# A two-layer graph network: layer 1's events over 244 ticks, and a block's stages in four ticks

### What does this kernel compute?

```python
h = jnp.maximum(_layernorm(x, axis=-1), 0.0)
def _layer(h, edge_feats, src, dst, deg, iso, Wn, Ws, Wi, num_nodes):
    msg = (h[src] + edge_feats) @ Wn.T
    agg = jax.ops.segment_sum(msg, dst, num_segments=num_nodes)
    agg = agg / jnp.maximum(deg, 1.0)[:, None]
    self_msg = jnp.where(iso[:, None], h @ Wi.T, h @ Ws.T)
    x = agg + self_msg
    return jnp.where(x >= 0, x, RRELU_SLOPE * x)
h = _layer(h, edge_feats, src, dst, deg, iso, Wn0, Ws0, Wi0, num_nodes)
h = _layer(h, edge_feats, src, dst, deg, iso, Wn1, Ws1, Wi1, num_nodes)
x = x + h
```

### What does the change do?

In layer 1 the events are spread over 244 ticks where they were spread over 270. The room that the plan gives to TensorE and VectorE in a tick when it places the stages is 26 and 30 in layer 1 (19 and 21 before). A stage of layer 1 has its first weighing one tick after its turning, its mean in the tick of its second weighing, and the three steps of its rows in one tick, the next one. Since several steps can now fall in one tick, the table of rows holds lists. Layer 0 is laid out as before.

```diff
-        span = 270 if layer else CHUNKS * dense + 20
+        span = 244 if layer else CHUNKS * dense + 20
...
-        pe.room, dve.room = 19, 21
+        pe.room, dve.room = (26, 30) if layer else (19, 21)
...
-            w = at + 1
+            w = at + 1 - layer
             for j in range(2):
                 w = pe.fit(w + 1, 7)
                 p.weigh_at[w] = (i, j)
-            p.mean_at[w + 1] = i
-            r = w + 2
+            p.mean_at[w + 1 - layer] = i
+            r = w + 2 - layer
             for step in range(3):
-                r = dve.fit(r + (step > 0), 6 if step < 2 else 9 if layer else 4)
-                p.rows_at[r] = (i, step)
+                r = dve.fit(r + (step > 0 and not layer), 6 if step < 2 else 9 if layer else 4)
+                p.rows_at.setdefault(r, []).append((i, step))
...
-                        if t in plan.rows_at and plan.rows_at[t][1] == 2:
-                            i = plan.rows_at[t][0]
+                        for i in [i for i, step in plan.rows_at.get(t, ()) if step == 2]:
                             store_block(plan.block0 + i)
...
-                        if t in plan.rows_at:
-                            i, step = plan.rows_at[t]
+                        for i, step in plan.rows_at.get(t, ()):
                             rows_out(layer, plan.block0 + i, plan.stages[i][1], step)
```

### What does the profiler show before the change?

The page is one execution under the profiler, slowest core; times in us unless marked ns, Lnnn a source line. Parts: engine busy times, 40 slices in busy tenths (PEclk is TensorE's granted clock), DMA queues, the critical chain, the costliest instruction groups (busy, mean ns, idle before and its releaser), DMA issues. The chain is left out here.

```text
span 1037.2 us, 24556 instructions
## 1 busy us (share of the span) xinstructions
PE 865.0 (83%) x8790; PEld 696.5 (67%) x8790; DVE 666.7 (64%) x2279; ACT 532.4 (51%) x535; POOL 647.4 (62%) x652
## 2 busy tenths in 40 slices
PE   2226889899796989879998994788899999999994
PEld 1113667678474766758766782676788888888883
DVE  5999788888787869779899777677212221222223
ACT  6911625454516344356362716825667666666641
POOL 2068777777777777767773004777777777766500
PEclk9997799999889889989999996898999999999997
DMA  6354868788869587799796233122566866866511
GB/s 170 127 158 125 250 199 246 223 247 242 239 173 277 163 238 208 209 258 262 204 274 179 76 113 111 48 84 62 152 196 178 237 205 176 234 189 170 172 37 36
DMA packets 230510, 185.32 MB, mean 179 GB/s; under 512 B 18994, under 2 KB 206962, under 8 KB 230388
## 3 DMA queue, kind: packets, MB, share of 16 engines
q1 hardware_dynamic: 206702, 138.54, 45.6%
q0 software_dynamic: 20480, 41.98, 14.7%
q10 hardware_dynamic: 3206, 3.20, 1.1%
HBM read 143.88 MB, written 39.77 MB: 177 GB/s over the span
## 5 line engine op out<-in xcount | busy, mean ns | idle before, releaser
L833 POOL DMA_INDIRECT rows_space<-h_rows,idx x640 | 641.6, 1002 | 338.4 <-issue 191.7
L1560 PE MATMUL p_all<-x_space,space 128*128 128x256 bf16 x4500 | 562.4, 277 | 18.9 <-ACT x_space L948 14.1
L1560 PEld LDWEIGHTS p_all<-x_space,space 128*128 128x128 bf16 x4500 | 446.6, 100 | 86.6 <-ACT x_space L948 20.2
L948 ACT ACTIVATE x_space<-space 128x2176 bf16<-128x2176 uint8 x180 | 348.9, 1976 | 38.2 <-PE p_all L1560 22.7
L1209 DVE TENSOR_TENSOR space<-space,p_all 128x238 f32 x516 | 203.2, 394 | 57.9 <-PE p_all L1492 49.7
L1492 PE MATMUL p_all<-hot_space 128*128 128x238 bf16 x516 | 141.1, 288 | 89.9 <-DVE space L1209 76.3
L1187 DVE TENSOR_SCALAR hot_space<-iota_code,code_tab,val_tab 128x238 bf16<-128x238 bf16 x516 | 177.9, 345 | 0.0
L931 ACT ACTIVATE u_sb<-p_all 128x257 f32<-128x257 f32 (+2 forms) x89 | 28.2, 317 | 231.8 <-PE p_all L1505 226.4
L1492 PEld LDWEIGHTS p_all<-hot_space 128*128 128x128 bf16 x516 | 57.4, 114 | 127.3 <-DVE hot_space L1187 106.6
L1285 DVE SCALAR_TENSOR_TENSOR y<-p_all,met,mean 128x128 f32<-128x128 f32 x100 | 30.2, 343 | 139.1 <-ACT mean L971 138.6
L1505 PE MATMUL p_all<-rows_space,hot_space 128*32 128x129 f32 (+1 forms) x2844 | 113.7, 295 | 3.7 <-DMA rows_space<-h_rows,idx 2.4
(11 more groups left out here) (142 smaller groups left out, 509.9 us busy)
## 6 DMA issues: line engine op xcount, KB each, us to landing
rows_space<-in_edge_attr SPq DMA_DIRECT2D x260, 192.0 KB
count_units<-space SPq DMA_DIRECT2D x24, 1088.0 KB, 8.9
space<-count_units SPq DMA_DIRECT2D x24, 1088.0 KB, 9.1
rows_space<-h_rows,idx POOLq DMA_INDIRECT x640
h_in<-h_rows SPq DMA_DIRECT2D x50, 128.0 KB
e_in<-e_sums SPq DMA_DIRECT2D x50, 128.0 KB
h_rows<-x_space SPq DMA_DIRECT2D x5, 640.0 KB, 3.3
e_sums<-acc SPq DMA_DIRECT2D x25, 128.0 KB, 3.5
```

What stands on the lines that cost most here:

```text
L833: pool.indirect_dma_start(out=to[:, q, :], out_offset=None, in_=h_dram[layer][:, :], in_offset=bass.IndirectOffsetOnAxis(ap=idx[:, s, q:q ...
L948: act.activation(piece_sb[:, n % PIECES, 0:g, half * UNIT_C:(half + 1) * UNIT_C], packed_u8[:, 0:g, at:at + UNIT_C, r], ACT.Copy).then_inc ...
L1560: ins = nc.tensor.matmul(p_prod[mg % 2], h_parts[:, part, GT * r + g, :], piece_sb[:, n % PIECES, g, :], start=(r == 0 and i == 0), stop=( ...
```

### How fast was the old version?

| | before |
|---|---|
| median of 3 runs | 1039.08 us (1038.85 to 1042.69) |
| profiled execution: time, span | 1039.1 us, 1037.2 us |
| TensorE matmul busy | 865.0 us (83%) |
| VectorE busy | 666.7 us (64%) |
| GpSimd busy | 647.4 us (62%) |
| ScalarE busy | 532.4 us (51%) |

### Faster or slower?

New time over old: 1.0037, so close to no change.

| | before | after |
|---|---|---|
| median of 20 runs each | 1039.4 us (1033.83 to 1042.69) | 1042.85 us (1040.31 to 1048.72) |
| ratio | | 1.0037, 95% interval 1.0024 to 1.0050 |
| span of the profiled execution | 1037.2 us | 1038.9 us |
| end of the last product matmul | 1012.06 us | 1030.35 us |
| from there to the end of the span | 25.1 us | 8.55 us |

The kernel became slower by 0.37%, where 0.9% faster was forecast.

What follows compares the result with a forecast made beforehand. TensorE's counting products were taken to set the pace, with serial work behind them. Products ending near 1016.5 us plus one stage and store of 11.7 us gave 1028, plus 1.9 us beyond the span 1030 us, range 1025 to 1037.

Steps and rivals of the forecast that it cites:

- The forecast's sum: Whole span: products end near 1016.5 us, one stage and its store of 11.7 us follow, plus 1.9 us: 1030 us.
- The end of the kernel: Behind the last product matmul: stage queue empty, only one stage and its store left, 11.7 us, where 25 us stood.
- The moved work: TensorE before the products' end: two stages, some 1.6 us each, and about 1.3 us for sums and placing of two events.
- That the gathers keep up: Layer 1 gathers on GpSimd: can end near 971 us, last full event wanted at about 983; enough, little to spare early.
- The strongest way to the other side: Counting ticks: VectorE and ScalarE block, events precede gathers; half a microsecond at 25 stages and 15 events, 1045 us; slower 0.05.

### Why was the prediction wrong?

A tick is one step of the plan that all engines walk through; an event is a group of edges whose rows GpSimd gathers and TensorE sums; a stage turns a finished block into output rows; the counting ticks are those in which TensorE and VectorE also build the matrix of edge counts.

The main cause: the denser events ask in the first part of layer 1 for rows that the gathers have not yet brought, and the two short stages in the counting ticks stall the same stretch; either alone loses most or all of what the short end wins. The forecast's sum had nothing for either: it put the end of the products at 1016.5 us, and they ended at 1030.35 us. With the first nine events back at their old ticks and those two stages back at eight ticks, and all else of the change kept, the kernel took 1030.54 us, against 1039.46 us before in the same runs and 1042.85 us with the whole change. With only those nine events put back it took 1036.15 us, with only the two stages put back 1043.92 us.

**The end of the kernel: right, and its gain undersized.** The forecast was that only one stage would be left behind the last product, 11.7 us to the end of the span. It was one stage, and it took 8.55 us, where three stages and two events had taken 25.1 us. TensorE now has products up to its last stage, and the granted clock from 1020 us to the end was 0.92 in place of 0.70. Of the 3.2 us under the forecast, some 1.5 us are the turning and weighing of that stage, which took 0.23 and 1.60 us instead of 0.54 and 2.83; the other 1.7 us lie behind VectorE's last step, in the store, and their cause was not traced.

**The moved work: right, a little small.** Two stages and the last two events were put at 4.5 us of TensorE's time ahead of the end of the products; by the traces they take 1.1 + 0.8 + 3.1 = 5.0 us. The stages were sized rightly (3.1 us against 3.2); the two events were put at 1.3 us and take 1.9.

**That the gathers keep up: wrong, and this is the step that failed.** The forecast compared the last full event with the end of the gathers (971 against 983 us) and called it "enough, with little to spare in the early ticks"; those early ticks were not worked out. The issue of an event's twelfth gather in the changed kernel, for the seventh and the eighth event:

```profile
744.58 0.94 POOL L833 DMA_INDIRECT rows_space<-h_rows,idx  x1 [0.30 <-issue]
...
759.56 0.94 POOL L833 DMA_INDIRECT rows_space<-h_rows,idx  x1 [0.30 <-issue]
```

That is one event in 15.0 us, 1.25 us a gather, and the kernel before issued these two at 744.58 and 759.69: GpSimd waits for nothing but its own issue there, so asking for its rows earlier did not bring them earlier. The eighth event's sums stood at tick 97 before and started without a wait for the gathers, at 768.7 us. The change asks for them at tick 88, and they start at 765.4. Nine ticks of twelve products, about 1.31 us each, are thus pushed behind a moment that came only 3.3 us earlier. With the two stages at eight ticks in both, the products end at 1030.43 us with the early events dense and at 1020.33 us with the first nine at their old ticks. Late in the layer GpSimd is ahead: in the run with the first nine events and the two stages put back, with the later events closer still (9.4 ticks apart) TensorE's only wait for gathers was 1.7 us, for an early event.

**The stall in the counting: foreseen in kind, wrong in place and size.** The strongest way to the other side named both causes, VectorE and ScalarE blocking in the counting ticks and events ahead of their gathers, and put them as half a microsecond at each of 25 stages and 15 events. That would be 20 us and, on the forecast of 1030, 1050 us, not the 1045 us that it gave; that 1045 is near the measured 1042.85 us is luck. The stall came from two stages only, both where TensorE depends on VectorE for its counting matmuls: they made the counting some 7 us longer (84.6 against 77.3 us with the events dense, 81.5 against 74.8 us with the first nine late), with a 4.6 us wait in one piece and products at half the clock after it. When ScalarE took the mean ahead of its unpack and clearing, that wait fell to 1.75 us, and the time stayed at 1042.29 us. In the later ticks TensorE does not hang on VectorE's counting; of its waits for a stage's rows, 3.12 us come after the counting, at 742 us, and the others up to the end of the products make 2.0 us.

**Why the parts do not add up.** With the events spread evenly over 244 ticks, taking away the stall (the two stages at eight ticks again) changed the time by +1.1 us, and the two intervals overlap; TensorE reached the early events sooner and waited for the gathers, 7.4 us in all. With the first nine events late, the same stall cost 5.6 us. So the stretch takes the time of the later of two floors, the end of the stall and the moment at which the eighth event's rows are there, and the changed kernel's 1.4 us of waits for gathers show only how far the second stands above the first. Apart from the waits for gathers, the early events bring the stages of ticks 70 and 79 together at 70 and 74, where the plan has no products, and TensorE waits 3.12 us for the rows of the first. This wait lies ahead of the eighth event, whose rows TensorE then waits for in any case; putting back the nine events also parts the two stages, and no run does one without the other.

### What carries over to other kernels?

When a plan draws work forward, set each item against the earliest moment its data can be there, item by item, and not only the last one; here the producer that starts late held up the beginning, although it was ahead at the end. A small wait in the profile does not show that a producer is harmless: a stall on the way to it may hide it, and taking away the stall then gains nothing. Where one engine feeds another in lockstep, do not place a wait for a third engine into its stream, and look at what that third engine has queued ahead.

### What did the runs show that was not expected?

An event's rows landed 2.7 us after the issue of its last gather where nothing else of size was moving (issue at 730.21, sums released at 732.88 us, in the run with the two stages put back), and 5.0 us after it (760.43 to 765.42) when two loads of stored counts, 1088 KB each, had been issued at 752.92 us. In the kernel before, the chain shows 6.8 us from an issue at 744.58 us, with such loads issued at 743.07. The gather's own work on GpSimd is 0.94 us in all of them. The Trainium skill, "DMA: Bandwidth & Descriptors", section "Queues, rings and completion order", says that a DMA engine takes turns between the queues that have work for it, a packet at a time. The longer landings agree with that; no run here took the loads away, so that they are the cause is not shown. The 2.3 us between the first two landings are part of the moment that held up the eighth event.

That both halves of a change are slower alone (the short stages 1047.7, the denser events 1053.5 us) than together (1042.85 us), while neither is the part that should be dropped, was not expected either.
